# Eight blocks per turn in the experts' TensorE loop, with all register loads at its head

### Which function is being tuned?

```
scores = softmax(xf @ gate_w.T + gate_b)
top_w, top_idx = top_k(scores, 2);  top_w = top_w / (sum(top_w) + 1e-20)
comb[token, top_idx] = top_w
for each expert:                       # weights uw, gw, dw, biases ub, gb, db
    h = silu((xf @ gw.T + gb) * (xf @ uw.T + ub))
    y += comb[:, expert] * (h @ dw.T + db)
```

### What does the change do?

TensorE's loop in the experts' stage takes eight blocks per turn. At the head of a turn it loads nine weight places (those of the block before and of its own eight) and eight bias selectors, 17 loads. Before it took two blocks, with three of each table loaded, six loads. The 57 blocks are now a first turn of eight as straight code, six turns of a loop, and the last block; before they were two pairs as straight code, 26 turns and the last block. The last block loads three values in place of four. The other engines' loops stay as they were.

```diff
+RUN = 8
...
-                def pair(b, half):
-                    last, this, following = entries(weights_at, b, 3, (EXPERTS - 1) * EXPERT_COLS)
-                    _, this_pick, following_pick = entries(picks_at, b, 3, (EXPERTS - 1) * P)
-                    body(b, 0, half, this, last, this_pick)
-                    body(b + 1, 1, half, following, this, following_pick)
+                def blocks(b, half):
+
+                    at = entries(weights_at, b, RUN + 1, (EXPERTS - 1) * EXPERT_COLS)
+                    picked = entries(picks_at, b + 1, RUN, (EXPERTS - 1) * P)
+                    for k in range(RUN):
+                        body(b + k, k % 2, half + k // 2, at[k + 1], at[k], picked[k])
 
                 def final(b):
                     last, this = entries(weights_at, b, 2, (EXPERTS - 1) * EXPERT_COLS)
-                    _, picked = entries(picks_at, b, 2, (EXPERTS - 1) * P)
+                    picked, = entries(picks_at, b + 1, 1, (EXPERTS - 1) * P)
                     body(b, 0, b // 2, this, last, picked)
                     turn_hidden(b)
                     down(b, this)
...
-                each_block(pe, pair, final)
+                blocks(0, 0)
+                with pe.Fori(1, (BLOCKS - 1) // RUN) as i:
+                    blocks(RUN * i, RUN // 2 * i)
+                final(BLOCKS - 1)
```

### Where does the old version spend its time?

How to read it: one execution, slowest core, us unless ns; L and a number is a source line. 1 busy time by engine, 2 the same in 40 slices (tenths; PEclk the granted TensorE clock), 3 DMA queues, 4 the chain that set the end, 5 groups by cost and what they waited for, 6 DMA issues and landing times. The chain is left out here.

```text
span 3530.8 us, 78984 instructions
## 1 busy us (share of the span) xinstructions
PE 2854.7 (81%) x25545; PEld 1853.3 (52%) x25546; DVE 1967.3 (56%) x5006; ACT 1596.0 (45%) x4199; POOL 1087.2 (31%) x1909
## 2 busy tenths in 40 slices
PE   6998998998998810888888768888888888889646
PEld 3655665665666510555555525555555555555412
DVE  4666666666666557222222246666666566666598
ACT  4455454454555432333333335455455455555333
POOL 3333333333333200222222134333334333333212
PEclk9999999999999955889999859999999999999875
DMA  2000000000000063000000160000000000000201
GB/s 72 16 19 13 14 18 13 16 17 13 20 13 15 5 202 117 25 25 24 25 25 25 33 203 13 16 18 13 14 18 13 14 18 13 13 16 12 67 0 38
DMA packets 80231, 111.62 MB, mean 32 GB/s; under 512 B 9067, under 2 KB 66363, under 8 KB 79627
## 3 DMA queue, kind: packets, MB, share of 16 engines
q1 hardware_dynamic: 74666, 95.48, 8.7%
q0 software_dynamic: 5472, 14.95, 1.3%
HBM read 86.54 MB, written 23.86 MB: 31 GB/s over the span
## 5 line engine op out<-in xcount | busy, mean ns | idle before, releaser
L326 POOL TENSOR_SCALAR att_probs<-att_probs,att_rinv 100x361 f32<-100x361 f32 x1024 | 577.0, 576 | 1343.2 <-DVE att_rinv L532 1340.1
L538 DVE COPY att_pt<-att_ptps 128x300 f32<-128x300 f32 x1024 | 433.1, 464 | 335.6 <-PE att_ptps L697 334.5
L432 ACT ACTIVATE att_probs<-att_masked,att_negmax 100x361 f32<-100x361 f32 x512 | 301.5, 590 | 467.4 <-DVE att_negmax L524 467.4
L432 ACT ACTIVATE att_probs<-att_score,att_negmax 100x361 f32<-100x361 f32 x512 | 283.1, 558 | 393.5 <-DVE att_negmax L527 393.5
L524 DVE CUSTOM_DVE_ANT_0 att_masked<-att_score,att_maskb 100x361 f32<-100x361 f32 x512 | 252.7, 532 | 244.7 <-PE att_score L688 241.7
L715 PE MATMUL att_av<-att_pt,att_v 128*64 128x100 f32 (+1 forms) x6144 | 379.0, 258 | 3.0 <-DVE att_pt L538 2.8
L527 DVE TENSOR_REDUCE att_negmax<-att_score 100x2 f32<-100x722 f32 x256 | 231.8, 905 | 227.4 <-PE att_score L688 227.3
L648 PE MATMUL att_ring<-att_c_hi,att_wkv_hi 128*128 128x361 f16 x512 | 170.0, 332 | 230.4 <-DVE att_k_lo L508 205.6
L697 PE MATMUL att_ptps<-att_ident,att_probs 100*128 100x100 f32 x3072 | 352.8, 250 | 3.3 <-POOL att_probs L326 2.8
L715 PEld LDWEIGHTS att_av<-att_pt,att_v 128*64 128x64 f32 (+1 forms) x6144 | 278.5, 137 | 142.4 <-issue 136.6
L697 PEld LDWEIGHTS att_ptps<-att_ident,att_probs 100*128 100x128 f32 x3072 | 310.2, 141 | 54.5 <-POOL att_probs L326 6.2
(11 more groups left out here) (280 smaller groups left out, 6774.2 us busy)
## 6 DMA issues: line engine op xcount, KB each, us to landing
route_w_stage<-in_moe_w SPq DMA_DIRECT2D x64, 316.0 KB, 3.3
att_c_main<-in_ctx_main SPq DMA_DIRECT2D x64, 180.5 KB, 2.6
att_c_rem<-in_ctx_rem SPq DMA_DIRECT2D x64, 180.5 KB, 2.7
rows<-att_out SPq DMA_DIRECT2D x64, 100.0 KB
sum_y<-moe_y SPq DMA_DIRECT2D x10, 640.0 KB, 9.6
att_x<-in_x SPq DMA_DIRECT2D x32, 100.0 KB
route_x<-rows SPq DMA_DIRECT2D x5, 640.0 KB, 5.4
moe_xn<-route_xn SPq DMA_DIRECT2D x5, 640.0 KB, 3.8
```

Source lines behind the costliest of these rows:

```text
L326: nc.gpsimd.tensor_scalar(probs[:, h % 4, 0:KEYS], probs[:, h % 4, 0:KEYS], rinv[:, h:h + 1], 1.0, ALU.mult, ALU.mult).then_inc(norm_done, 1)
L432: nc.scalar.activation(probs[:, h % 4, 0:KEYS], src, ACT.Exp, scale=sign, bias=negmax[:, h:h + 1], accum_out=rowsum[:, h:h + 1]).then_inc( ...
L538: nc.vector.tensor_copy(pt_sb[:, h % PT_RING, :], pt_ps[h % 2][:, 0:KEY_TILES * SEQ]).then_inc(pt_done, 1)
```

### What were the times without the change?

| what | value |
|---|---|
| median of the runs | 3535.58 us (3535.47 to 3536.03) |
| the profiled execution, its own time | 3532.74 us |
| its span in the trace | 3530.8 us |
| granted TensorE clock, mean of the span | 0.915 |
| TensorE matmul busy, whole span | 2854.7 us (81%) |
| experts' stage, 1421 to 2008 us of the span: TensorE matmul busy | 516.85 of 587 us |
| the same stretch: VectorE, ScalarE, GpSimd busy | 148.60, 203.20, 129.53 us |
| the same stretch: granted clock | 0.91 |
| 1711 to 1716 us and 1716 to 1721 us: granted clock | 0.66 and 1.00 |

### Faster or slower?

Run time went down by 1.7%.

| | before | after |
|---|---|---|
| median of four runs | 3535.52 us | 3476.47 us (3472.94 to 3479.92) |
| ratio | | 0.9829, 95% interval 0.9815 to 0.9844 |
| the profiled execution, its own time | 3532.74 us | 3479.92 us |
| its span | 3530.8 us | 3477.6 us |
| idle of TensorE put down to its own issue, experts' stage | 77.2 us, 29 stops | 55.5 us, 8 stops |

The sum stage follows the experts' stage. It starts 62.8 us earlier, and the span ends 53.2 us earlier: 9.6 us of the gain are given back behind it. The profiled execution of the changed kernel is the slowest of its four; by the medians the kernel gained 59.05 us (1.7%), so a part of the 9.6 us belongs to that execution.

A forecast was written before the change was run, and what follows sets the result against it. The prediction took TensorE to set the pace in the experts' stage. Savings of 15 us in idle at heads and 31 us in half clock, 46 us together, gave 3489 us, between 3473 and 3508 us.

The forecast's parts named there:

- the mechanism: Experts' stage: fewer loop heads save TensorE idle during register loads and half-clock time behind them, 46 us together.
- two terms of the gain: Experts' stage, TensorE: about 15 us saved in idle at the heads and 31 us in half clock behind them.
- Each load 0.45 us, a head of 17 loads 8.1 us: TensorE's loop heads: about 0.45 us per load plus 0.05 us for its address, from 2.57 to 8.1 us.
- The first head: First TensorE head of the experts' stage: its 7.7 us was to grow by about 5 us.
- The saving of idle: TensorE's heads in the experts' stage: stops shrink by about 15 us in all.
- The statement that TensorE waits in this stage for nothing else: Experts' stage: TensorE's one wait is for its own issue, 77.2 us in 29 places at the heads.
- The clock gives back 31 us: Matmuls behind heads: half clock costs 1.7 us at about 25 heads before, perhaps 1.9 us at six after; 31 us saved.
- Nothing for fetching the code: TensorE's loop in the experts' stage: the body grows fourfold, yet no cost was expected for fetching it.
- The stages behind start earlier by the whole sum: Stages after the experts' stage: they start earlier by the full 46 us saved there.

### Why was the prediction right in its range, and which of its steps missed?

The kernel went from 3535.52 to 3476.47 us. The prediction was 3489 us, between 3473 and 3508 us: the mechanism was right, two terms of the gain were too small (15 and 31 us, which came to 21.7 and 38.8 us), a loss of 9.6 us behind the stage in the profiled execution was left out, and they cancel in part. So the nearness of the total is partly luck.

**The main cause.** TensorE stopped at the head of each turn until its sequencer had read the tables and tested the values, and behind each stop its matmuls ran for about 3 us at the half clock, 1.2 in place of 2.4 GHz. Eight blocks per turn bring 8 such stops in place of 29. In the profiled execution that saved 21.7 us of idle (77.2 to 55.5 us) and 40.0 us in the blocks themselves, which are the same matmuls. At the full rate two blocks take 16.69 us and eight take 66.58 us, as runs without the range tests showed. The first block of all has no block before it to finish, about 3.3 us of work less (an estimate: the seven transposes and 21 matmuls of that work took 0.77 and 2.49 us at full rate in the trace; it is the same on both sides). So the 28 stretches of before lost 512.7 - (28 x 16.69 - 3.3) = 48.7 us to the clock, and the seven of after 472.7 - (7 x 66.58 - 3.3) = 9.9 us: 38.8 of the 40.0 us are the clock, the rest is the seams between pairs. The larger part of the gain is thus the clock.

**That it is the heads and not the loop.** With eight blocks per turn but the tables read before each pair, as before, the kernel took 3523.47 us: fewer jumps back and a longer body are worth 14 us at most. With the two-block loop of before, its jumps and its 29 heads, but without the tests of the values, it took 3435.06 us. With eight blocks per turn and every test kept, but the values read block by block behind queued matmuls, it took 3431.45 us at a clock of 1.00. The stops do it.

**"Each load 0.45 us, a head of 17 loads 8.1 us": the price was off and wrongly explained.** A table is read by one instruction for all its values. The cost per value is the test of its range, 0.30 us: without the tests a head's idle fell from 7.11 to 2.06 us, for 17 values. The two reads are the other part of a head, 0.78 us each before; after, 0.86 us and, for the eight selectors, 2.1 us. Eleven more tests (3.3 us) and 1.3 us more for the second read are about the 4.5 us by which a head grew, where 5.5 had been put. The first head grew by 4.4 us, not 5. The saving of idle was 21.7 us, not 15. The statement that TensorE waits in this stage for nothing else was also too strong: both traces have one wait of 39 us for the DMA of the first gathered rows. It lies before the first head and is the same in both (39.0 and 38.9 us), so it changes nothing in the sum.

**"The clock gives back 31 us": the mechanism held, the size was 38.8 us.** Of the 29 heads all but the last, 28, were followed by half clock, not 25. The straight code had been counted out, but its heads show it too: behind the stop of 1.98 us, which the matmul at 1438.94 us ended, the fourteen matmuls took 1443.04 - 1438.94 = 4.10 us.

```profile
1443.04 0.93 PE L1451 MATMUL experts_bank<-experts_ident,experts_h 128*128 128x128 f32 x7
```

The 28 stretches lost 48.7 / 28 = 1.74 us each. And behind the longer stops the loss was smaller, 9.9 / 7 = 1.4 us, not 1.9: a longer stop did not cost more clock.

The page "TensorE: Matmul & The Clock Gate" of the Trainium skill, section "A second HAM failure mode: psum-queue depth-cycling", tells of a kernel that cycles through PSUM banks, where short and frequent idles between groups of matmuls made the clock swing between half and full and so cost throughput, while the median matmul kept its full-rate time. The traces agree, with stops of another origin: 0.91 in the stage with a stop of 2.57 us every two blocks, 1.00 with one of 0.8 us.

**"Nothing for fetching the code": held.** The full-rate time of eight blocks in the long body, 66.58 us, is no more than four times that of two in the short one (66.76 us), so neither the longer code nor the 17 values held in registers slowed the matmuls. The stop after a jump back, 2.06 us without the tests, is less than its two reads took (0.84 and 1.95 us). With the tables read before each pair, a head behind a jump back stopped for 2.57 us in the long body as in the short one.

**"The stages behind start earlier by the whole sum": held for their start, not for their end.** The sum stage began 62.8 us earlier, the end came 53.2 us earlier. In the second attention the same 675 matmuls, from 2156 to 2231 us before and 2093.4 to 2173.1 us after, took 75.0 and 79.7 us. These are the stretches (us, busy of PE, PEld, DVE, ACT, POOL, then the granted clock), of before and of after:

```profile
2156.00:2231.00 75.00, 66.89 (x675) 44.57 (x674) 47.81 (x155) 39.57 (x108) 28.66 (x52) 1.00 0.06 17
```

```profile
2093.40:2173.10 79.70, 71.23 (x675) 46.46 (x674) 48.12 (x155) 39.56 (x108) 28.52 (x52) 0.94 0.06 16
```

The clock was 1.00 in one and 0.94 in the other, with nearly the same waits for VectorE ahead of the matmuls (8.1 and 8.4 us in all, 1.2 us the longest in both). From the start of the sum stage to the last projection of this attention the changed kernel lost 7.7 us, in what follows 1.9 us. In the four experiments the first of these stretches was 0 to 4 us longer than before, in no order of their gain. So it does not follow the change of the loop. That it goes with where the matmuls fall in time is a guess; why the clock fell there wasn't tried. The runs of the changed kernel spread over 7.0 us; those of before spread over 0.9 us beside them, and over 7.1 us beside the experiments.

### What carries over to other kernels?

Where TensorE stops at each turn of a loop for its own sequencer, count the stop twice: its idle, and the half clock behind it, which was the larger part of the gain here (and was absent behind stops of up to 1.3 us). Before unrolling, look at what the sequencer does in the stop: two blocks per turn without the tests of the values took 3435 us, less than eight blocks per turn with them. Then look at where the values are read: with eight blocks per turn and the tests kept, the kernel took 3476 us with 17 values at one head and 3431 us with the same values read block by block, behind queued matmuls; with three of each table before every pair it took 3523 us, where each of 28 stops of over 1.8 us had half clock behind it.

### What did the runs show of the hardware?

- Idle of 1.8 to 2.8 us before a pair brought half clock each time when it came every two blocks (about 18 us of matmuls between). Idle of 1.9 to 2.1 us, every eight blocks (about 67 us between), brought it once in six, and idle of 7.0 to 7.3 us at the same distance each time. Idle of 0.8 and of 1.0 to 1.3 us never did. The runs don't tell the rule behind this.
- One read of a table into registers took 0.30 us for one value, 0.78 us for three, 0.84 to 0.86 us for nine weight places, but 2.07 to 2.15 us for eight selectors, in every loop head of the changed kernel (median 1.95 us without the tests). Both tables are rows of SBUF of the same kind; the selectors are read from one place further on. The cause is open. The page "DMA: Bandwidth & Descriptors" of the Trainium skill, section "Latency and other measured facts", puts the floor of a `tensor_load` at about 600 ns. The trace differs, with medians of 302 and 305 ns in the kernel that read one value at a time from these tables; its rows are

```profile
L1471 PEldq TENSOR_LOAD <-moe_weights_at x57: 296/305/722, 1417.8 to 1895.9; - x57
L1471 PEldq TENSOR_LOAD <-moe_picks_at x57: 296/302/317, 1419.2 to 1897.1; - x57
```
